# Query projection from the keys' normalized blocks, with six staging buffers, in a transformer layer on eight cores

## The chip, the cores and the metric

The kernel runs as one program on all 8 cores of a Trainium2 chip. The metric is the device time of the slowest core in microseconds. There are four sequences, and two cores share one: each takes every other chunk of 128 positions as its queries, 2048 in all, and computes the keys and values of all 4096 positions for itself. Cores do not talk to each other.

A core has TensorE (PE, matrix products into PSUM), VectorE (DVE), ScalarE (ACT), GpSimd (POOL) and SyncE (SP), which here only issues DMA transfers, one after the other, each after the semaphores that it waits for. Transfers issued by POOL go on a queue of their own.

## The reference, cut to what matters

```python
x = x + attention(layernorm(x), Wqk, bqk, Wv, bv)     # 4 x 4096 x 1024, 16 heads of 64, causal
x = x + ffn(layernorm(x))                             # ternary weights, 1024 -> 4096 -> 4096 -> 4096 -> 1024
# attention: qk = xn @ Wqk + bqk; v = xn @ Wv + bv; softmax(q k^T / 8, causal) v
# ffn: h = silu(x w1 s1) * (x w2 s2); h = gelu(h h1 sh1); h = gelu(h h2 sh2); h w3 s3
```

The layer norm has no weights, so the same normalized rows feed the projections of queries, keys and values.

## The kernel before

The path used is `_build_ternary`. A first stage projects keys, queries and values; the feed-forward follows in four blocks of 512 queries. Attention is cut into four groups of 512 queries: group 0 runs between the slots of the first stage, groups 1 to 3 between those of the first three feed-forward blocks.

**Order of the first stage.** `SEQ` (line 1022) lists twelve blocks of 512 rows: A blocks are keys and values of four chunks (two pairs), B blocks are queries. The order is A0, A1, B0, A2 to A7, B1, B2, B3. Work is counted in slots of eight products into one PSUM bank: an A block has 8 key slots (lines 1439 to 1442) and 8 value slots (1457 to 1461), a B block 8 query slots; 160 slots in all (`GA`). Each product has 512 columns. Every block, A or B, is loaded from HBM as 2 MB (`x_load`, line 1155), its statistics are taken on VectorE (1553, 1554), its rows scaled on ScalarE (`ln_tile`, 1900), transposed on TensorE (1408) and copied back by VectorE (1576). The blocks take turns in two buffers.

**A key or query slot.** ScalarE adds the bias and writes bf16 into one of three staging buffers `kst` (1926); it waits first until the store of three slots earlier has landed. VectorE multiplies the staged tile with the sum in PSUM (`square`, 1587), and TensorE adds the squares up over a head's columns (`lengths`, 1415), one slot later; from their maxima a bound for the softmax is made. SyncE stores the tile to HBM (1227): 128 KB, keys in runs of 512 bytes, queries of 1 KB.

**A value slot.** VectorE adds the bias into `vst` (1645); after the eighth, SyncE stores all of it, 1040 KB (1240). There is one such buffer.

**SyncE's queue** runs through the slots in order: for each, the loads and stores of attention due there (`attention`, 1197), then the slot's store. A block's x load stands behind the store of key slot 5 and waits for the scaling of the block whose buffer it takes. After the last slot come the feed-forward's weights through a ring of nine buffers (1277).

**POOL** loads the projection weights through four buffers and casts them to bf16, 24 pieces of 512 KB (1312 to 1319): keys first, then values, then queries. After that it forms sums of the feed-forward weights, 72 jobs (1331 to 1336), which go back to HBM.

**Attention in the first stage.** 66 steps of group 0 stand at fixed slots, from slot 47 on, over 88 slots (`want`, 1109). A step is scores on TensorE (1387), exponentials on ScalarE (1880) and, two steps on, value products (1360). When a head ends, VectorE divides and adds it to the residual (`head_out`, 1632), and the next head's value products wait for that. Heads' keys, queries and values are loaded by SyncE two heads ahead.

**The feed-forward** of a block has 32 slot pairs on w1 and w2 (1492), two layers of 16 pairs with seven products each of 256 columns (1473), and the output (1529). VectorE forms sums between them (`sums`, 1709 to 1714).

Of the kernel before, what the change touches and what calls it, by code (L numbers as in the profile page):

```python
# [23 lines left out]
NS = 9  # L24
NXS = 2
# [819 lines left out]
def _build_ternary():  # L845
# [48 lines left out]
    qn = sb("qn", [16, 4], F32)  # L894
# [18 lines left out]
    stg = [sb(f"stg{i}", [128, 8, 128], F32, es_s) for i in range(4)]  # L913
# [17 lines left out]
    kst = [sb(f"kst{i}", [128, 512], BF16, es_a) for i in range(3)]  # L931
# [41 lines left out]
    s_stg = [sem(f"stg{i}") for i in range(4)]  # L973
    s_x = [sem(f"x{i}") for i in range(2)]
    s_kout = [sem(f"kout{i}") for i in range(3)]
# [25 lines left out]
    s_m2 = sem("m2")  # L1001
# [20 lines left out]
    SEQ = [("A", 0), ("A", 1), ("B", 0)] + [("A", a) for a in range(2, 8)] + [("B", b) for b in range(1, 4)]  # L1022
    NSEQ = 12
    A_SLOT = [0]
    for kind, _ in SEQ:
        A_SLOT.append(A_SLOT[-1] + (16 if kind == "A" else 8))
    GA = A_SLOT[-1]

    def k_ord(i, kc):
        return i * 8 + kc  # L1030

    def place(i, t):

        return 128 * ((0, 2, 1, 3)[t] if i < NSEQ and SEQ[i][0] == "A" else t)
# [96 lines left out]
    LOAD_K_AT.setdefault(43, []).extend([0, 1])  # L1131
    LOAD_V_AT.setdefault(43, []).extend([0, 1])
# [8 lines left out]
    def kout_wait(g, idx):  # L1141

        g.wait_ge(s_kout[idx % 3], 16 * (idx // 3 + 1))


    def sync_prog(g):
        def x_load(n):
            if n == 12:
# [3 lines left out]
            else:  # L1152
                kind, r = SEQ[n]
                src = (x_kv if kind == "A" else x_q)[r * 512:(r + 1) * 512, :]
            g.dma_start(out=xbuf[n % 2][:], in_=src.rearrange("(t p) d -> p t d", p=128)).then_inc(s_x[n % 2], 16)

        def stored(H):

            if H in (0, 16, 32):
                last = {0: 2, 16: 9, 32: 11}[H]  # L1160
                for kc in (5, 6, 7):
                    kout_wait(g, k_ord(last, kc))
                g.wait_ge(s_vout, 16 * (2 if H == 0 else 8))
# [51 lines left out]
        n = 0  # L1215
        for i, (kind, r) in enumerate(SEQ):
            for kc in range(8):
                attention(n)
                idx = k_ord(i, kc)
                g.wait_ge(s_fa, idx + 1)  # L1220
                if kind == "A":

                    dst = k_sp[kc * 128:(kc + 1) * 128, :, 2 * r:2 * r + 2, :].rearrange("d e n k -> d e (n k)")
                    src = kst[idx % 3][:].rearrange("d (e x) -> d e x", e=2)
                else:
                    dst, src = q_sp[kc * 128:(kc + 1) * 128, r * 512:(r + 1) * 512], kst[idx % 3][:]
                g.dma_start(out=dst, in_=src).then_inc(s_kout[idx % 3], 16)
                if i == 0 and kc == 1:
                    g.wait_ge(s_lnap, 4)
                    x_load(2)  # L1230
                if kc == 5 and i + 3 <= 12:
                    g.wait_ge(s_lnap, 4 * (i + 2))
                    x_load(i + 3)
                n += 1
            if kind == "A":
                for _ in range(8):
                    attention(n)
                    n += 1
                g.wait_ge(s_fd, n)
# [865 lines left out]
```

## Time and profile before

| | |
|---|---|
| median of 3 runs | 3234.64 us (3211.95 to 3243.19) |
| the profiled execution | 3214.71 us |
| its span, core 5, the slowest | 3213.2 us |
| spans of the eight cores | 3170.2 to 3213.2 us |
| busy: PE, DVE, ACT, POOL | 92%, 41%, 38%, 23% |
| moved by DMA | 532.06 MB, mean 166 GB/s |
| first stage, core 5 | 0 to 602.9 us |
| chain that ended last, by engine | PE 81%, DMA 7%, DVE 6% |

How to read it: times are microseconds from the span's start, on core 5 unless another is named. A group of equal instructions is given with its count (x8), its time from first start to last end, and in brackets how long the engine had been idle and what ended that. Products are pipelined, so the start of the next group says more of a group's cost than its own end. The granted clock is a share of 2.4 GHz. "To landing" is the time from a transfer's issue until all of it has arrived.

### The profile page before, as it was taken

To read this page: it belongs to the slowest core of one execution; us is meant where nothing else is said; L and a number is where in the kernel's file an instruction comes from. 1 tells how busy PE (TensorE), PEld (TensorE's weight loads), DVE (VectorE), ACT (ScalarE), POOL (GpSimd) and SP (SyncE) were. 2 spreads that over 40 slices of the span, in tenths; PEclk is the share of its full clock that TensorE was granted. 3 is DMA by queue.
4 is the path that set the end of the run, shared out by engine and by line. 5 is a ranking of instruction groups with operands and counts; after the bars stand their busy time and mean duration, and the time that the engine had idled before them with its cause. 6 is when DMAs were issued, how large, how long until landed. Compare 5 with 4: busy or idle time off the path is not lost.

```text
span 3213.2 us, 67607 instructions; the slowest of 8 cores (3170.2 to 3213.2 us)
## 1 busy us (share of the span) xinstructions
PE 2952.3 (92%) x25058; PEld 2069.0 (64%) x25058; DVE 1321.8 (41%) x3114; ACT 1234.5 (38%) x1213; POOL 724.6 (23%) x484
## 2 busy tenths in 40 slices
PE   3877858788899999999999999999999999999999
PEld 1333423335788885458888864478878864688885
DVE  3444435686533334543333335433323345433334
ACT  1233433323444441445555524556656621111110
POOL 5789878999500000000000000000000000000000
PEclk8998989899999999999999999999999999999999
DMA  9887897657766666345555574355555453355555
GB/s 256 194 204 218 198 186 203 191 171 207 196 161 159 163 160 202 119 111 163 156 149 156 157 215 137 88 144 156 156 150 156 137 186 119 114 152 148 153 151 178
DMA packets 307342, 532.06 MB, mean 166 GB/s; under 512 B 30672, under 2 KB 112848, under 8 KB 307024
## 3 DMA queue, kind: packets, MB, share of 16 engines
q1 hardware_dynamic: 282832, 439.63, 50.5%
q0 software_dynamic: 24192, 88.09, 9.3%
q8 instruction: 211, 3.46, 0.5%
q14 instruction: 107, 0.88, 0.1%
HBM read 451.98 MB, written 75.63 MB: 164 GB/s over the span
## 4 chain that ended last, share of the span: by engine, by line
PE 81%; DMA 7%; DVE 6%; issue 2%; ACT 2%; SPq 1%; DVEq 0%; POOL 0%; ACTq 0%; POOLq 0%
PE pf L1473 49%; PE pf L1492 12%; PE pf L1529 5%; PE psc L1387 4%; PE pav L1360 4%; DMA k_sp<-kst 3%; PE pf L1440 3%; PE pf L1458 3%; DVE opnd L1709 2%; DMA q_sp<-kst 1%; DMA ring<-yc 1%; DVE opnd L1712 1%; ACT kst L1926 1%; DMA xbuf<-x_kv 1%; PE pt L1408 1%
## 5 line engine op out<-in xcount | busy, mean ns | idle before, releaser
L1473 PE MATMUL pf<-opnd,ring 128*128 128x256 bf16 x14336 | 1611.9, 273 | 13.5 <-DVE u L1779 11.2
L1473 PEld LDWEIGHTS pf<-opnd,ring 128*128 128x128 fp8e4 x14336 | 1386.4, 98 | 258.1 <-issue 97.7
L1875 ACT ACTIVATE ptb<-psc,mb 128x2048 bf16<-128x2048 f32 x192 | 378.1, 1969 | 310.0 <-PE psc L1387 309.1
L1492 PE MATMUL pf<-xn_fm,ring 128*128 128x512 bf16 x2048 | 468.9, 387 | 21.7 <-DVE th L1741 18.3
L1492 PEld LDWEIGHTS pf<-xn_fm,ring 128*128 128x128 fp8e4 x2048 | 197.7, 99 | 284.8 <-issue 67.9
L1880 ACT ACTIVATE ptb<-psc,mb 128x1024 bf16<-128x1024 f32 (+3 forms) x256 | 193.1, 793 | 282.1 <-PE psc L1387 281.2
L1360 PE MATMUL pav<-vb,ptb 128*128 128x65 bf16 x4352 | 193.0, 194 | 82.6 <-DVE xs L1632 69.9
L1360 PEld LDWEIGHTS pav<-vb,ptb 128*128 128x128 bf16 x4352 | 179.5, 98 | 122.6 <-issue 99.3
L1529 PE MATMUL pf<-ring,opnd 128*128 128x512 fp8e4 x896 | 201.0, 385 | 13.3 <-DMA ring<-yc 13.3
L1440 PE MATMUL pf<-xn_fm,wqk_bf 128*128 128x512 bf16 x768 | 203.2, 414 | 10.7 <-DVE xn_fm L1576 10.7
L1952 ACT ACTIVATE opnd<-cc,c_sh 128x512 bf16<-128x512 f32 x128 | 92.7, 724 | 295.9 <-DVE cc L1783 294.8
L1972 ACT ACTIVATE th<-pf,s1h 128x512 f32<-128x512 f32 x128 | 88.2, 689 | 296.2 <-PE pf L1492 294.5
L1387 PE MATMUL psc<-qb,kb 64*128 64x512 bf16 (+3 forms) x1280 | 179.8, 351 | 7.4 <-ACT ptb L1875 7.4
L1529 PEld LDWEIGHTS pf<-ring,opnd 128*128 128x128 bf16 x896 | 87.9, 99 | 119.6 <-issue 20.9
L1587 DVE SCALAR_TENSOR_TENSOR ksq<-pf,bqk_c,kst 128x512 bf16<-128x512 f32 x96 | 71.9, 750 | 203.8 <-ACT kst L1926 203.1
L1331 POOL TENSOR_TENSOR qsum<-qin 128x1024 fp8e4<-128x1024 fp8e4 x72 | 145.4, 2019 | 39.8 <-DMA qin<-hq 39.1
L1926 ACT ACTIVATE kst<-pf,bqk_c 128x512 bf16<-128x512 f32 x96 | 66.0, 689 | 229.5 <-PE pf L1440 136.6
L1336 POOL TENSOR_TENSOR qsum<-qin,qsum 128x1024 fp8e4<-128x1024 fp8e4 x72 | 145.7, 2023 | 10.3
L1440 PEld LDWEIGHTS pf<-xn_fm,wqk_bf 128*128 128x128 bf16 x768 | 76.3, 105 | 108.3 <-issue 44.0
L1332 POOL TENSOR_TENSOR qsum<-qin 128x1024 fp8e4<-128x1024 fp8e4 x72 | 145.1, 2015 | 0.0
L1334 POOL TENSOR_TENSOR qsum<-qsum,qin 128x1024 fp8e4<-128x1024 fp8e4 x72 | 144.6, 2008 | 0.0
L1746 DVE SCALAR_TENSOR_TENSOR opnd<-pf,s,th 128x512 bf16<-128x512 f32 x128 | 96.1, 751 | 105.4 <-PE pf L1492 103.0
(86 smaller groups left out, 2219.4 us busy)
## 6 DMA issues: line engine op xcount, KB each, us to landing
ring<-hc SPq DMA_DIRECT2D x512, 256.0 KB, 3.7
ring<-hq SPq DMA_DIRECT2D x384, 256.0 KB, 3.4
qin<-hq POOLq DMA_DIRECT2D x64, 512.0 KB, 7.6
hc<-qsum POOLq DMA_DIRECT2D x64, 512.0 KB, 5.2
ring<-w SPq DMA_DIRECT2D x128, 256.0 KB, 3.0
xbuf<-x_kv SPq DMA_DIRECT2D x8, 2048.0 KB, 14.1
ring<-yc SPq DMA_DIRECT2D x64, 256.0 KB, 4.3
ring<-yq SPq DMA_DIRECT2D x48, 256.0 KB, 3.8
```

Of the source, the lines that this page charges most:

```text
L1331: g.tensor_tensor(q[:, 0, :], w[:, 2, :], w[:, 3, :], ALU.add, saturate=False).then_inc(s_qs, 1)
L1332: g.tensor_tensor(q[:, 2, :], w[:, 0, :], w[:, 2, :], ALU.subtract, saturate=False)
L1334: g.tensor_tensor(q[:, 1, :], q[:, 0, :], w[:, 0, :], ALU.subtract, saturate=False).then_inc(s_qs, 1)
L1336: g.tensor_tensor(q[:, 3, :], w[:, 1, :], q[:, 1, :], ALU.subtract, saturate=False).then_inc(s_qsum, 1)
L1360: ins = g.matmul(pav[:, t * 65:t * 65 + 65], buf[:, c0:c0 + 128], vb[H % 2][:, 2 * pr + e, :], start=(pr == 0 and e == 0 and t == 0), stop ...
L1387: ins = g.matmul(psc[:, c0 + e * 512 + off:c0 + e * 512 + 512], kb[H % 2][e * 64:e * 64 + 64, pr * 128:(pr + 1) * 128], qb[H % 2][e * 64:e ...
L1440: ins = g.matmul(pf[n % 3][:], wqk_bf[:, ic, col0 + kc * 128:col0 + (kc + 1) * 128], xn[:, ic, :], start=(ic == 0), stop=(ic == 7))
L1473: ins = g.matmul(pf[n % 3][:, 0:256], ring[r % NS][:, k * 128:(k + 1) * 128], opnd[:, slot(m, k), :], start=(k == 0), stop=(k == 15))
L1492: ins = g.matmul(pf[n % 3][:], ring[r % NS][:, (j * 8 + ic) * 128:(j * 8 + ic + 1) * 128], xn_fm0[:, ic, :], start=(ic == 0), stop=(ic == 7))
L1529: ins = g.matmul(pf[n % 3][:], T0[:, slot(m, k), tp * 128:tp * 128 + 128], ring[r % NS][:, (k % 4) * 512:(k % 4) * 512 + 512], start=(k == ...
L1875: g.activation(buf[:], psc[:], AF.Exp, scale=0.125, bias=bias).then_inc(s_exp, 1)
L1880: ins = g.activation(buf[:, ui * 1024:ui * 1024 + 1024].rearrange("p (e q) -> p e q", e=2)[:, :, off:512], psc[:, c0:c0 + 1024].rearrange( ...
```

## The change

- The twelve blocks become eight. Each core's copy of x is reordered by the host so that its own chunk is the first of every pair; the mask of the second core is swapped to match. A block's chunks are placed so that its two own chunks are the first 256 columns, and the queries are projected from those: 8 query slots of 256 columns in each block.
- `PROJ` gives the slots: keys, values, queries in blocks 0 to 6, keys, queries, values in block 7; 192 in all. Query tiles are stored as 128 x 256, in runs of 512 bytes. The x load of the queries is gone from this stage; attention still reads `x_q` for the residual.
- Six staging buffers `kst` in place of three.
- Each x load is four transfers with a semaphore each, and statistics wait for their own tile.
- The loads of the projection weights go from POOL's queue to SyncE's, through eight buffers: the first eight between the x loads of blocks 0 and 1, eight more after that, and the last eight one behind each key store of block 0.
- The fourth x load is issued in block 0, ahead of its value slots; the x load for the feed-forward at key slot 2 of block 7.
- The 66 attention steps start at slot 54 and are spread over 108 slots.
- Maxima of the lengths are taken one slot later, and query maxima are combined by pairs of blocks.

```diff
+NK = 6
...
-    stg = [sb(f"stg{i}", [128, 8, 128], F32, es_s) for i in range(4)]
+    stg = [sb(f"stg{i}", [128, 8, 128], F32, es_s) for i in range(8)]
...
-    kst = [sb(f"kst{i}", [128, 512], BF16, es_a) for i in range(3)]
+    kst = [sb(f"kst{i}", [128, 512], BF16, es_a) for i in range(NK)]
...
-    SEQ = [("A", 0), ("A", 1), ("B", 0)] + [("A", a) for a in range(2, 8)] + [("B", b) for b in range(1, 4)]
-    NSEQ = 12
...
+    NSEQ = 8
+    PROJ = []
+    for i in range(NSEQ):
+        PROJ += [(i, part, c) for part in ("KVQ" if i + 1 < NSEQ else "KQV") for c in range(8)]
+    GA = len(PROJ)
...
-                want = 47 + i * 88 // n
+                want = 54 + i * 108 // n
...
+            for t in range(4):
+                g.dma_start(out=xbuf[n % 2][:, t, :], in_=src[t * 128:(t + 1) * 128, :]).then_inc(s_x[n % 2][t], 16)
+
+        def stage(j):
...
+            if j >= 8:
+                g.wait_ge(s_cast, j - 7)
+            g.dma_start(out=stg[j % 8][:], in_=src).then_inc(s_stg[j % 8], 16)
...
         x_load(0)
-        g.wait_ge(s_cast, 5)
+        for j in range(8):
+            stage(j)
         x_load(1)
         g.dma_start(out=bvb[:], in_=bvb_d).then_inc(s_cst2, 16)
+        for j in range(8, 16):
+            stage(j)
...
+        for n, (i, part, c) in enumerate(PROJ):
+            attention(n)
+            if part != "V":
+                idx = KQ_ORD[n]
                 g.wait_ge(s_fa, idx + 1)
...
-                    dst, src = q_sp[kc * 128:(kc + 1) * 128, r * 512:(r + 1) * 512], kst[idx % 3][:]
+                    dst, src = q_sp[c * 128:(c + 1) * 128, i * 256:(i + 1) * 256], kst[idx % NK][:, 0:256]
+                g.dma_start(out=dst, in_=src).then_inc(s_kout[idx % NK], 16)
+            elif c == 7:
+                g.wait_ge(s_fd, n + 1)
+                g.dma_start(out=v_sp[:, :, i * 4:i * 4 + 4, :].rearrange("h p c x -> p h (c x)"),
                             in_=vst[:].rearrange("p h c x -> p h (c x)")).then_inc(s_vout, 16)
+            if i == 0 and part == "K":
+                stage(16 + c)
+
+            if (i, part, c) == (0, "K", 1):
+                g.wait_ge(s_lnap, 4)
+                x_load(2)
+            if (i, part, c) == (0, "V", 0) or (1 <= i <= 4 and part == "K" and c == 5):
+                g.wait_ge(s_lnap, 4 * (i + 2))
+                x_load(i + 3)
+            if (i, part, c) == (7, "K", 2):
+                x_load(NSEQ)
...
-        for j in range(4):
-            g.dma_start(out=stg[j][:], in_=stage_src(j)).then_inc(s_stg[j], 16)
         for j in range(24):
-            g.wait_ge(s_stg[j % 4], 16 * (j // 4 + 1))
-            g.tensor_copy(stage_dst(j), stg[j % 4][:]).then_inc(s_cast, 1)
...
+            g.wait_ge(s_stg[j % 8], 16 * (j // 8 + 1))
+            g.tensor_copy(stage_dst(j), stg[j % 8][:]).then_inc(s_cast, 1)
...
+                col0, w = (1024 + c * 128, 512) if part == "K" else (c * 128, 256)
+                for ic in range(8):
+                    ins = g.matmul(pf[n % 3][:, 0:w], wqk_bf[:, ic, col0:col0 + 128], xn[:, ic, 0:w],
+                                   start=(ic == 0), stop=(ic == 7))
+            ins.then_inc(s_fmm, 1)
+            if n - 1 in KQ_ORD:
+                lengths(n - 1)
+            if part == "V" and c % 2 == 1:
+                tile_transposes(i + 1, c // 2, xn_tm[(i + 1) % 2])
...
+            if i <= 5 and (part == "K" and c >= 4):
+                tile_stats(i + 2, c - 4, xbuf[i % 2])
...
+            if i == 7 and part == "Q" and c >= 4:
+                tile_stats(NSEQ, c - 4, xbuf[0])
...
-        g.wait_ge(s_vout, 16 * 8)
+        for idx in range(16 * NSEQ - NK, 16 * NSEQ):
+            kout_wait(g, idx)
+        g.wait_ge(s_vout, 16 * NSEQ)
...
-                if idx >= 3:
-                    kout_wait(g, idx - 3)
...
+                if idx >= NK:
+                    kout_wait(g, idx - NK)
+                    g.wait_ge(s_fd, KQ[idx - NK] + 1)
+                g.activation(kst[idx % NK][:, 0:w], pf[n % 3][:, 0:w], AF.Identity,
+                             bias=bqk_c[:, col:col + 1]).then_inc(s_fa, 1)
...
-        per_core = [{"mk": np.ascontiguousarray(np.stack(m, axis=1))} for m in ((hmat, none), (one, hmat))]
+        per_core = [{"mk": np.ascontiguousarray(np.stack(m, axis=1))} for m in ((hmat, none), (hmat, one))]
...
+            m["x_kv"] = np.ascontiguousarray(xb.reshape(16, 2, 128, D)[:, [cp, 1 - cp]].reshape(S, D))
```

## Rows read from the trace of the kernel before

**Rows 1.** By stretch: PE, PEld, DVE, ACT, POOL busy (x count), clock, DMA share, GB/s.

```profile
36.00:99.00 63.00, 37.78 (x168) 16.11 (x166) 24.95 (x49) 10.41 (x14) 36.64 (x34) 0.81 0.85 246
99.00:139.00 40.00, 33.57 (x168) 15.42 (x168) 19.96 (x36) 10.22 (x13) 35.96 (x24) 0.96 0.88 211
...
284.00:340.00 56.00, 43.41 (x281) 20.42 (x279) 26.18 (x53) 22.05 (x27) 50.32 (x33) 0.91 0.85 217
...
450.00:500.00 50.00, 30.34 (x182) 13.80 (x181) 17.53 (x37) 16.06 (x21) 39.25 (x26) 0.80 0.89 183
```

**Rows 2.** Waits, 0 to 600 us: total us, times, longest.

```profile
ACT kst L1926 <- DMA k_sp<-kst: 64.4, 10, 13.3
```

**Rows 3.** Timeline of SyncE's queue: start us, us.

```profile
282.90 0.36 SPq L1240 DMA_DIRECT2D v_sp<-vst  x1
287.09 0.60 SPq L1227 DMA_DIRECT2D k_sp<-kst  x1
```

**Rows 4.** Timeline of ScalarE, the fourth key slot of that block.

```profile
298.10 0.69 ACT L1926 ACTIVATE kst<-pf,bqk_c 128x512 bf16<-128x512 f32 x1 [4.17 <-DMA k_sp<-kst]
```

**Rows 5.** Timeline of TensorE in that block.

```profile
284.23 1.90 PE L1440 MATMUL pf<-xn_fm,wqk_bf 128*128 128x512 bf16 x8
...
286.62 1.90 PE L1440 MATMUL pf<-xn_fm,wqk_bf 128*128 128x512 bf16 x8
...
300.92 0.60 PE L1360 MATMUL pav<-vb,ptb 128*128 128x65 bf16 x8 [7.10 <-DVE xs L1632]
...
301.99 3.29 PE L1440 MATMUL pf<-xn_fm,wqk_bf 128*128 128x512 bf16 x8
```

**Rows 6.** DMA issues: count, KB each, median us to landing.

```profile
xbuf<-x_kv SPq DMA_DIRECT2D x8, 2048.0 KB, 14.1
...
v_sp<-vst SPq DMA_DIRECT2D x8, 1040.0 KB, 14.3
```

**Rows 7.** Timeline of TensorE, no attention: key slots, then value slots.

```profile
119.84 1.89 PE L1440 MATMUL pf<-xn_fm,wqk_bf 128*128 128x512 bf16 x8
...
121.78 1.89 PE L1458 MATMUL pf<-wv_bf,xn_fm 128*128 128x512 bf16 x8
...
129.98 3.62 PE L1458 MATMUL pf<-wv_bf,xn_fm 128*128 128x512 bf16 x16
...
133.88 3.62 PE L1458 MATMUL pf<-wv_bf,xn_fm 128*128 128x512 bf16 x16
```

**Rows 8.** Products of 256 columns: the page's weight loads, then TensorE's timeline.

```profile
L1473 PEld LDWEIGHTS pf<-opnd,ring 128*128 128x128 fp8e4 x14336 | 1386.4, 98 | 258.1 <-issue 97.7
...
786.01 7.16 PE L1473 MATMUL pf<-opnd,ring 128*128 128x256 bf16 x64
```

**Rows 9.** Timeline of POOL: the last weight cast.

```profile
80.63 1.04 POOL L1316 CAST wqk_bf<-stg 128x1024 bf16<-128x1024 f32 x1 [0.73 <-DMA stg<-wqk]
```

**Rows 10.** Timeline of TensorE: the feed-forward starts.

```profile
602.88 9.88 PE L1492 MATMUL pf<-xn_fm,ring 128*128 128x512 bf16 x32 [3.36 <-DMA ring<-w]
```

**Rows 11.** The page, 40 slices of 80 us: POOL.

```profile
POOL 5789878999500000000000000000000000000000
```

**Rows 12.** Timeline of VectorE: first copy of a pair, three of 24 pairs.

```profile
785.22 0.42 DVE L1762 COPY m1s<-pf 128x256 f32<-128x256 f32 x1 [1.25 <-PE pf L1473]
...
856.52 0.42 DVE L1762 COPY m1s<-pf 128x256 f32<-128x256 f32 x1 [1.25 <-PE pf L1473]
...
968.33 0.43 DVE L1762 COPY m1s<-pf 128x256 f32<-128x256 f32 x1 [1.26 <-PE pf L1473]
```

**Rows 13.** Line 1709: ns min/median/max, first and last start.

```profile
L1709 DVE TENSOR_TENSOR opnd<-opnd x192: 283/291/6808, 617.2 to 3161.4; 128x256 bf16<-128x256 bf16 x192
```

**Rows 14.** Lines 1492 and 1529 on core 1, then 1529 on core 5.

```profile
L1492 PE MATMUL pf<-xn_fm,ring x2048: 376/379/634, 571.3 to 2723.9; 128*128 128x512 bf16 x187
...
L1529 PE MATMUL pf<-ring,opnd x896: 376/379/634, 1190.2 to 3164.9; 128*128 128x512 fp8e4 x180
...
L1529 PE MATMUL pf<-ring,opnd x896: 376/379/634, 1230.2 to 3207.9; 128*128 128x512 fp8e4 x180
```

More of the change, by code:

```diff
@@ L893, in _build_ternary @@
     kn = sb("kn", [16, 8], F32)
-    qn = sb("qn", [16, 4], F32)
+    qn = sb("qn", [16, 8], F32)
+    qn4 = [sb(f"qn4_{i}", [16, 4], F32) for i in range(2)]
     kmax = [sb(f"kmax{i}", [16, 1], F32) for i in range(2)]
@@ L972, in _build_ternary @@
     s_cst2 = sem("cst2")
-    s_stg = [sem(f"stg{i}") for i in range(4)]
-    s_x = [sem(f"x{i}") for i in range(2)]
-    s_kout = [sem(f"kout{i}") for i in range(3)]
+    s_stg = [sem(f"stg{i}") for i in range(8)]
+    s_x = [[sem(f"x{i}_{t}") for t in range(4)] for i in range(2)]
+    s_kout = [sem(f"kout{i}") for i in range(NK)]
     s_vout = sem("vout")
@@ L1019, in _build_ternary, with n_kind @@
     s_hev = sem("hev")
-    SEQ = [("A", 0), ("A", 1), ("B", 0)] + [("A", a) for a in range(2, 8)] + [("B", b) for b in range(1, 4)]
-    NSEQ = 12
[L1024 to L1030, printed above, removed]
+    NSEQ = 8
[3 more added lines that the diff above has]
+    GA = len(PROJ)
+    PROJ_AT = {key: n for n, key in enumerate(PROJ)}
+    KQ = [n for n, (_, part, _) in enumerate(PROJ) if part != "V"]
+    KQ_ORD = {n: idx for idx, n in enumerate(KQ)}
+    def n_kind(n):
+        return PROJ[n][1], PROJ[n][2]
     def place(i, t):
-        return 128 * ((0, 2, 1, 3)[t] if i < NSEQ and SEQ[i][0] == "A" else t)
+        return 128 * ((0, 2, 1, 3)[t] if i < NSEQ else t)
     PROD = ((0, 0), (1, 1), (4, 5), (3, 4), (2, 7), (5, 6), (6, 3))
@@ new lines, in tensor_prog @@
+            if part == "K" and c == 0:
+                g.wait_ge(s_trdv, 4 * (i + 1))
+            if (i, part, c) == (2, "K", 4):
+                bounds(0)
+            attention(n)
+            wait_read(g, n - 3)
+            if i == 0:
+                g.wait_ge(s_cast, {"K": c + 1, "V": 12 + 4 * (c % 2), "Q": 17 + c}[part])
+            if part == "V":
+                t, half = c // 2, c % 2
+                for ic in range(8):
+                    ins = g.matmul(pf[n % 3][:], xn[:, ic, place(i, t):place(i, t) + 128],
+                                   wv_bf[:, ic, half * 512:(half + 1) * 512], start=(ic == 0), stop=(ic == 7))
+            else:
+                col0, w = (1024 + c * 128, 512) if part == "K" else (c * 128, 256)
+                for ic in range(8):
+                    ins = g.matmul(pf[n % 3][:, 0:w], wqk_bf[:, ic, col0:col0 + 128], xn[:, ic, 0:w],
+                                   start=(ic == 0), stop=(ic == 7))
@@ L1577, in tile_copy, with square @@
                           ).then_inc(s_trdv, 1)
-        def square(i, kc, n):
-            idx = k_ord(i, kc)
-            kind = SEQ[i][0]
-            col = kc + 8 if kind == "A" else kc
+        def square(n):
+            idx = KQ_ORD[n]
+            kind, c = n_kind(n)
+            col, w = (c + 8, 512) if kind == "K" else (c, 256)
             g.wait_ge(s_fa, idx + 1)
@@ L1639, in attention, with value_tile @@
                 head_out(H)
-        def value_tile(i, t, half, n):
+        def value_tile(n):
+            i, _, c = PROJ[n]
+            t, half = c // 2, c % 2
             g.wait_ge(s_fmm, n + 1)
-            if t == 0 and half == 0 and SEQ[i][1] >= 1:
-                g.wait_ge(s_vout, 16 * SEQ[i][1])
+            if c == 0 and i >= 1:
+                g.wait_ge(s_vout, 16 * i)
             g.tensor_tensor(vst[:, half * 8:half * 8 + 8, t, 0:64],
@@ L1696, in vector_prog @@
                 g.tensor_mul(s12[:], s1h[:], scc["s2"][:])
-            if kind == "A":
-                for t in range(4):
-                    for half in range(2):
-                        attention(n)
-                        value_tile(i, t, half, n)
-                        n += 1
-                    tile_copy(i + 1, t, xn_fm[(i + 1) % 2])
         def sums(opnd, k):
```

245 lines of the change are left out of this document (95 added, 150 removed).

## The prediction

> **What bounds the kernel now.** I read the busy time by stretch first, to find where TensorE is not the limit. From the feed-forward's start at 602.9 us [rows 10] TensorE is nearly always busy; before it, it is not. A block of keys with attention beside it takes 56 us and keeps TensorE busy for 43, with VectorE at 26, ScalarE at 22 and the DMA engines at 0.85 [rows 1]: no engine is full, so something in the order of the work is late. The waits say what: ScalarE stood 64.4 us for key stores to free a staging buffer [rows 2]. One block shows the sequence. The store of the values, 1040 KB, leaves SyncE's queue at 282.90, the next block's first key store at 287.09 behind it [rows 3]. A value store lands 14.3 us after its issue [rows 6], so about 297.2. The fourth key slot needs the first slot's buffer; ScalarE gets it at 298.10 [rows 4]. Meanwhile VectorE waits for that staged key, the finished head waits behind VectorE's square, and TensorE stands 7.10 us; its next eight products take 3.29 us where the block's first took 1.90 [rows 5], the granted clock having fallen towards the lower of its two levels, 1.2 and 2.4 GHz. So a block loses some 8.5 us where three buffers meet one store. The stretch ends at 602.9, and that is the time that the change can move.
>
> **What it removes.** The four query blocks go: 16 tiles of normalization (load, statistics, scaling, transposes, copy), 8 MB in 16 tile-sized pieces, and their stalls. The 32 query slots of 512 columns become 64 of 256. That adds 256 products, 256 weight loads, 32 evictions, 32 squares and 32 stores, and keeps the columns streamed. 64 products of 256 columns take about 7.1 us, 0.111 us each, with a weight load of 98 ns in each [rows 8], so half-wide products cost half, and a slot's eight cost 0.89 us. A rule speaks against this: the Trainium skill, "TensorE: Matmul & The Clock Gate", section "The mechanism", says that a weight load overlaps products in flight only where its row group differs. By it the 256 extra loads would stand in the open and add 256 x 98 ns = 25 us; the rows just named show them hidden, and the sum has nothing for them.
>
> **The slots.** Without attention a key slot with its length product takes 121.78 - 119.84 = 1.94 us, two value slots with a tile's transposes 133.88 - 129.98 = 3.90 us [rows 7]. Eight key slots make 15.5 us, eight value slots 15.6, together 31.1. A query slot lies between TensorE's own 0.89 + 0.11 = 1.0 us and a key slot's 1.94, since its length product waits for ScalarE and VectorE; their work on it is halved too, so I take 1.15, near the lower end: 9.2 us for eight. An attention step costs 286.62 - 284.23 - 1.73 = 0.66 us, where 1.73 is eight ninths of 1.94 [rows 5, 7]. The block from 284 has 12 steps (three heads): 31.1 + 7.9 of work, 8.5 of the stall, so 8.5 of its 56 remain for the three heads' other waits, 2.8 each; I keep that price.
>
> **Six buffers.** The value store now stands ahead of the query stores of its own block, not of key stores. It is issued some 1.5 us after the last value product and lands 14.3 us later; query slot 6 needs slot 0's buffer, whose store is behind it, so ScalarE gets it 16 us after the value slots. Six narrow slots last 6 x 1.15 = 7 us without attention, 10 with it: the three extra buffers are spent on slots half as long, and a stall remains. I take 17.5 us for the query phase. Its bounds are 13 (no wait, with steps) and 22 (landing at 19 us, the longest that three buffers' waits of 13.3 us [rows 2] after 6 us of slots imply). One slower slot at the lower clock adds 1.5.
>
> **Startup.** The weight loads leave POOL's queue for SyncE's, where each from the ninth on waits for a cast, and the key stores, the x loads and the head loads queue behind them. POOL sheds 24 issues; SyncE takes them, and each x load becomes four: some 50 more issues at 0.4 to 0.6 us [rows 3], 25 us in 500 of a queue that mostly waits, so I cost them at nothing; were SyncE always late, they would be on the path. The bytes stay: by the last weight cast, 81.7 us [rows 9], 24 x 512 KB of weights, three x loads, the bias and eight key stores have moved, 19,970 KB or 244 KB/us. In the changed kernel the fourth x load and the first value store follow on that queue before query store 0: with POOL's first loads 24,100 KB, so 99 us, and the block with its queries ends at 102. Bounds: 84 (only the last cast counts) and 110 (both transfers in series at 14.1 and 14.3 us after 81 [rows 6]). Before, block 0 ended at 99 without queries [rows 1]. The split x loads let statistics start earlier; that is hidden by the weights, and worth nothing here.
>
> **The sum.** Block 0 ends at 102. Block 1: 31.1 + 17.5 + 1.5 = 50. Block 2, six steps and 1.5 heads in its key and value slots: 31.1 + 4 + 4.2 + 17.5 + 1.5 = 58. Blocks 3 to 6, 9.8 steps and 2.45 heads there: 31.1 + 6.5 + 6.9 + 17.5 + 1.5 = 63.5 each, 254. Block 7, whose queries come before its values and carry four statistics: 15.5 + 9.2 + 2.7 + 15.6 = 43. Together 507. Then a wait that the change adds: the last value store goes out just ahead of the feed-forward's first weights on the same queue, and VectorE waits for it too. It costs 1.5 + 14.3 + 2 = 18 us, against 3.36 us of such waiting now [rows 10]; bounds 5 and 24. The feed-forward starts at 525 where it was 603: 78 us won.
>
> **What is given back.** POOL's weight sums run until about 850 us [rows 11] and the change leaves them there, as the casts end at the same time. While they run, line 1709 takes up to 6.8 us against a median of 0.29 [rows 13], and the feed-forward's pairs come every (856.52 - 785.22)/4 = 17.8 us; after, every (968.33 - 856.52)/8 = 14.0 [rows 12]. An overlap 78 us longer holds 4.4 pairs at 3.8 us: 17 us at most. At least it is nothing: core 1 starts this stage 31.6 us before core 5 and reaches line 1529 40 us before it [rows 10, 14]. I take 9, between the two, as neither row is nearer.
>
> So 69 us leave the profiled execution: 3214.7 becomes 3145.7. The median of the runs, 3234.64, is 1.0062 of the profiled time; on that footing the forecast is **3165 us**.
>
> **Rivals.** *The query phase does not wait.* If the value store lands within the slots, each of six phases falls to 12 us and the lower clock goes: 6 x 7 = 42 more, 4 given back, so 3214.7 - 107 = 3107.7, or 3127. For it: the store's median holds contention that a shorter stage may lack. Against: the same store, and smaller query rows behind it. Chance 0.14. *The x load ends up ahead of the value store in every block*, as forecast for block 0, because SyncE, which waits in order for heads and casts, reaches it late. Then 14 us more in each of six blocks, 84: 3145.7 + 84 = 3230, or 3250: no change. For it: SyncE's queue is one line. Against: the x load is issued at the sixth key slot, 20 us ahead, and lands in 14.1 [rows 6]. Chance 0.12. *Slower: the DMA engines set the stage.* Without POOL's sums the changed stage moves 62,100 KB, before 70,300; the sums add 96 KB/us from 82 us on. Before, that is (70,300 - 7,900)/602.9 + 96 = 199.6 KB/us; at that rate the changed stage ends at 54,200/103.6 = 523 us, where my sum has it, so there is no slack to beat it by much. The stretch 450 to 500 moved 183 GB/s, 179 KB/us, at a share of 0.89 [rows 1]. At that rate it ends at 54,200/83 = 653 us, 50 later than now: 3265, or 3285. It decides below 186 GB/s. For it: query rows shrink from 1 KB to 512 bytes. Against: those are 4 of 100 MB, and the stretch from 99 to 139 moved 211 GB/s at 0.88. Chance 0.06. The forecast has 0.68.
>
> **Numbers.** Within the forecast the query phases move it by 27 us either way, block 0 by 18 down and 8 up, the overlap by 9. These ends, some of them together, give 3116 to 3208; the range, 3110 to 3213, holds the forecast and most of the first rival. This measurement tells about 1% from no change, so faster means below 3202: nearly all of the forecast (0.66), the first rival (0.14) and the edge of the second (0.03) make 0.83; same 0.11, slower 0.06.
>
> **What will show it.** Line 1440's last product near 490 and line 1492's first near 525; a block near 63 us; value stores followed by ScalarE waiting for a query store in slots 6 and 7, not in key slots; a wait of some 15 us for ring weights before line 1492; pairs at 17.8 us until about 850. It is wrong if query slots take near 1.9 us, if blocks lose time to SyncE's order, or if the DMA share rises while the rate falls.

## The result, and the profile after

The changed kernel takes 3194.22 us against 3225.95 us for the kernel before, measured together. The ratio is **0.9878, 95% interval 0.9848 to 0.9908**: faster by 1.2%, some 39 us. The forecast was 3165 us; on the footing of the 3234.64 us that it started from, the ratio gives 3195 us, inside the range and 30 us above the forecast. So a little over half of the 69 us that were predicted is there.

Both medians count executions in which one half of the cores ran slower at a lower clock and the ratio leaves these out, and as the profiled executions of the changed kernel and e2 (cores 4 to 7) and of e5 (cores 0 to 3) are of this kind, every boundary here is the mean of cores 0 to 3 (of cores 4 to 7 for e5). Rows are of core 2 unless another is named.

| mean of cores 0 to 3, us | before | after |
|---|---|---|
| first product of the feed-forward | 589.2 | 552.7 |
| from there to the first product of its layers | 163.1 | 164.3 |
| the two layers | 454.0 | 462.8 |
| span | 3186.4 | 3157.6 |

The first stage is 36.5 us shorter, where 78 were forecast; the layers are 8.8 us longer, where 9 were forecast. On these four cores the two profiled executions lie 28.8 us apart; no trace shows the other 10 us that the ratio gives. Line numbers moved: 1440 is 1456 now, 1926 is 1929, 1492 is 1489, 1473 is 1470.

The waits of core 2 up to 570 us (total us, times, longest) show what became of [rows 2].

```profile
ACT kst L1929 <- DMA q_sp<-kst: 42.1, 10, 9.2
...
DVE stats L1549 <- DMA xbuf<-x_kv: 26.0, 6, 19.5
...
ACT kst L1929 <- DMA k_sp<-kst: 13.6, 3, 8.9
PE pf L1489 <- DMA ring<-w: 12.2, 1, 12.2
```

The wait for key stores has all but gone, and the one for query stores has grown: ten times, some four us each. The feed-forward's first weights are waited for longer than in [rows 10], and one wait of 19.5 us for an x load stands in block 0. Block 2's query phase shows the first of them, in timelines of SyncE, ScalarE and TensorE (start us, us, engine, line, operation, count, idle before and its releaser).

```profile
204.34 0.38 SPq L1251 DMA_DIRECT2D v_sp<-vst  x1
205.54 4.77 SPq L1248 DMA_DIRECT2D q_sp<-kst  x2
...
212.89 0.47 ACT L1929 ACTIVATE kst<-pf,bqk_c 128x256 bf16<-128x256 f32 x1 [0.51 <-PE pf L1456]
...
220.34 0.47 ACT L1929 ACTIVATE kst<-pf,bqk_c 128x256 bf16<-128x256 f32 x1 [4.52 <-DMA q_sp<-kst]
...
210.66 1.05 PE L1456 MATMUL pf<-xn_fm,wqk_bf 128*128 128x256 bf16 x8
211.54 0.27 PE L1428 MATMUL pn<-ksq,ohm 128*128 128x256 bf16 x1
...
221.62 0.37 PE L1428 MATMUL pn<-ksq,ohm 128*128 128x256 bf16 x1 [4.68 <-DVE ksq L1583]
...
223.10 3.19 PE L1456 MATMUL pf<-xn_fm,wqk_bf 128*128 128x512 bf16 x7 [0.33 <-issue]
```

The value store leaves at 204.34, the query stores behind it; query slot 5 is evicted at 212.89 and slot 6, the first whose buffer has to come back, at 220.34. TensorE stands 4.68 us for the squares, and its next group takes 3.19 us where 1.89 is usual: the granted clock was 0.50 from 223 to 226 us, the lower of its two levels, 1.2 and 2.4 GHz. These rows also price half-wide products: eight of 256 columns begin at 210.66 and the next group at 211.54, 0.88 us later.

Block 0 is where the changed kernel differs most. Timelines of SyncE, ScalarE and VectorE:

```profile
4.20 19.08 SPq L1174 DMA_DIRECT2D stg<-wqk  x8
...
29.26 19.82 SPq L1174 DMA_DIRECT2D stg<-wv  x8
...
53.19 0.62 SPq L1248 DMA_DIRECT2D k_sp<-kst  x1
...
56.25 3.89 SPq L1162 DMA_DIRECT2D xbuf<-x_kv  x4
...
56.87 0.69 ACT L1929 ACTIVATE kst<-pf,bqk_c 128x512 bf16<-128x512 f32 x1 [8.89 <-DMA k_sp<-kst]
...
64.39 0.69 DVE L1549 BATCH_NORM_STATS2 stats<-xbuf 128x6 f32<-128x512 f32 x1 [19.45 <-DMA xbuf<-x_kv]
```

The first key tile was staged at 29.92, but its store is issued at 53.19, behind sixteen weight pieces and the second x load. The third x load follows at 56.25, and its statistics, which stand among the key slots in VectorE's program, hold the squares for 19.45 us. The handover to the feed-forward, in timelines of SyncE and TensorE:

```profile
531.65 0.37 SPq L1251 DMA_DIRECT2D v_sp<-vst  x1
532.07 21.23 SPq L1299 DMA_DIRECT2D ring<-w  x11
...
543.38 1.44 PE L1489 MATMUL pf<-xn_fm,ring 128*128 128x512 bf16 x3 [12.16 <-DMA ring<-w]
```

### The profile page after: what moved, and what is told of

Its sections match the earlier page's. It is cut to its first block, busy times and chain, and to the rows that moved or that the text cites. A ratio compares the mean times of both kernels' runs of the same rounds, so it can differ in the third digit from the quotient of the medians.

```text
span 3277.6 us, 68153 instructions; the slowest of 8 cores (3146.8 to 3277.6 us)
## 1 busy us (share of the span) xinstructions
PE 3028.6 (92%) x25218; PEld 2125.0 (65%) x25218; DVE 1299.9 (40%) x3080; ACT 1219.9 (37%) x1223; POOL 703.6 (21%) x460
## 4 chain that ended last, share of the span: by engine, by line
PE 82%; DMA 6%; DVE 6%; SPq 2%; issue 2%; ACT 1%; DVEq 0%; ACTq 0%
PE pf L1470 50%; PE pf L1489 11%; PE pf L1526 6%; PE psc L1397 4%; PE pav L1370 4%; DMA q_sp<-kst 3%; PE pf L1451 3%; PE pf L1456 3%; DVE opnd L1715 2%; SPq L1174 1%; DVE opnd L1718 1%; DMA ring<-yc 1%; DMA qb<-q_sp 1%; PE pt L1418 1%; ACT kst L1929 1%
## 5 line engine op out<-in xcount | busy, mean ns | idle before, releaser
L1470 PE MATMUL pf<-opnd,ring 128*128 128x256 bf16 x14336 | 1686.5, 281 | 8.8 <-DVE u L1784 6.4
L1470 PEld LDWEIGHTS pf<-opnd,ring 128*128 128x128 fp8e4 x14336 | 1423.2, 101 | 291.3 <-issue 93.0
L1885 ACT ACTIVATE ptb<-psc,mb 128x1024 bf16<-128x1024 f32 (+3 forms) x256 | 192.7, 791 | 250.1 <-PE psc L1397 248.6
L1526 PE MATMUL pf<-ring,opnd 128*128 128x512 fp8e4 x896 | 210.7, 398 | 15.1 <-DMA ring<-yc 15.1
L1958 ACT ACTIVATE opnd<-cc,c_sh 128x512 bf16<-128x512 f32 x128 | 92.4, 722 | 346.9 <-DVE cc L1788 345.8
L1456 PE MATMUL pf<-xn_fm,wqk_bf 128*128 128x256 bf16 (+1 forms) x1024 | 210.6, 355 | 1.1 <-DVE xn_fm L1572 1.0
L1929 ACT ACTIVATE kst<-pf,bqk_c 128x256 bf16<-128x256 f32 (+1 forms) x128 | 73.8, 580 | 245.3 <-PE pf L1456 166.6
L1583 DVE SCALAR_TENSOR_TENSOR ksq<-pf,bqk_c,kst 128x256 bf16<-128x256 f32 (+1 forms) x128 | 78.3, 615 | 213.6 <-ACT kst L1929 210.1
L1456 PEld LDWEIGHTS pf<-xn_fm,wqk_bf 128*128 128x128 bf16 x1024 | 100.1, 103 | 82.9 <-issue 36.8
L1961 ACT ACTIVATE opnd<-cc,c_sh 128x512 bf16<-128x512 f32 x128 | 91.0, 711 | 130.2 <-DVE cc L1796 130.2
```

What stands on the lines that cost most here:

```text
L1456: ins = g.matmul(pf[n % 3][:, 0:w], wqk_bf[:, ic, col0:col0 + 128], xn[:, ic, 0:w], start=(ic == 0), stop=(ic == 7))
L1470: ins = g.matmul(pf[n % 3][:, 0:256], ring[r % NS][:, k * 128:(k + 1) * 128], opnd[:, slot(m, k), :], start=(k == 0), stop=(k == 15))
L1526: ins = g.matmul(pf[n % 3][:], T0[:, slot(m, k), tp * 128:tp * 128 + 128], ring[r % NS][:, (k % 4) * 512:(k % 4) * 512 + 512], start=(k == ...
L1885: ins = g.activation(buf[:, ui * 1024:ui * 1024 + 1024].rearrange("p (e q) -> p e q", e=2)[:, :, off:512], psc[:, c0:c0 + 1024].rearrange( ...
```

## The experiments

Twelve kernels ran. "Start" is the first product of the feed-forward. The two halves of the cores in one execution differ by up to 15 us in it (e11: 533.2 and 518.5), so a smaller difference between two profiles is not told apart by this number alone. Where the ratio is none, only the start and the rows are read.

| kernel | ratio to before, 95% interval | start, us |
|---|---|---|
| before | 1 | 589.2 |
| changed | 0.9878 [0.9848, 0.9908] | 552.7 |
| e1 changed, three buffers | 1.0071 [1.0030, 1.0113] | 627.1 |
| e2 changed, own query buffers | 0.9871 [0.9831, 0.9911] | 557.5 |
| e3 before, six buffers | 0.9828 [0.9742, 0.9914] | 544.4 |
| e4 changed, value store halved | 0.9814 [0.9730, 0.9897] | 544.2 |
| e5 changed, other order in block 0 | none | 546.5 |
| e6 changed, handover | 0.9861 [0.9832, 0.9889] | 552.8 |
| e7 e4, e5 and e6 | 0.9831 [0.9788, 0.9873] | 532.4 |
| e8 changed, short sums | none | 606.0 |
| e9 changed, sums held | none | 532.7 |
| e10 e7 and more | 0.9776 [0.9742, 0.9810] | 515.8 |
| e11 e4 and e6 | 0.9803 [0.9771, 0.9835] | 533.2 |
| e12 e3, value store halved | 0.9825 [0.9785, 0.9864] | 529.8 |

**e1 and e3: the two parts of the change apart.** The first pair of lines is e1's, against the changed kernel; the second is e3's, against the kernel before.

```diff
-NK = 6
+NK = 3
...
-    kst = [sb(f"kst{i}", [128, 512], BF16, es_a) for i in range(3)]
+    kst = [sb(f"kst{i}", [128, 512], BF16, es_a) for i in range(6)]
```

> The changed kernel with three staging buffers instead of six, all else kept. Theory A (a staging buffer waits for a store that is queued behind the value store): the wait moves from query slot 6 to query slot 3, a query phase lasts about 22 us instead of 17, seven of them 33 us; the feed-forward starts about 586 us instead of 553 (mean of cores 0 to 3), ratio to the kernel before about 0.998. Theory B (the DMA engines' rate sets the first stage, at a share of 0.85): the wait is only counted elsewhere, the start stays near 553 and the ratio near 0.988.

> The kernel before with six staging buffers and nothing else of the change. Theory A: in the old order six full-width slots of 2.1 us cover most of the value store's 14 us, so the stall of some 8 us per key block falls to 1 or 2; with the waits in the query blocks about 45 us, the feed-forward starts near 545 instead of 589 (mean of cores 0 to 3), ratio about 0.986: the buffers alone would give as much as the whole change. Theory B: within 10 us of the kernel before, ratio 0.997 to 1.000.

The waits up to 620 us, of e1:

```profile
ACT kst L1929 <- DMA q_sp<-kst: 109.3, 21, 14.5
ACT kst L1929 <- DMA k_sp<-kst: 39.2, 7, 24.0
```

and of e3:

```profile
ACT kst L1926 <- DMA q_sp<-kst: 6.1, 1, 6.1
ACT kst L1926 <- DMA k_sp<-kst: 5.9, 3, 3.1
```

The four kernels make a square. Three buffers: the new order costs 0.7%. Six buffers: the old order stands at 0.9828, the new at 0.9878, with intervals that overlap. So the buffers alone give about as much as the whole change, as far as these intervals tell, and the new order needs them to break even: in e1 ScalarE waits 109.3 us for query stores, where the value store stands ahead of slots half as long. With the old order six buffers leave 12 us of waits for stores altogether. Both theories' numbers for e1 were too low; e3 came out as theory A had it.

**e2: eight narrow buffers for queries, three for keys.**

```diff
+    qst = [sb(f"qst{i}", [128, 256], BF16, es_a) for i in range(8)]
...
+        if part == "K":
+            return kst[(8 * i + c) % 3], s_kout[(8 * i + c) % 3]
+        return qst[c], s_qo[c]
```

> The changed kernel with eight half-width buffers for the queries and three for the keys, so that no query slot needs a buffer of its own block. Theory A: the wait of 5 to 9 us in query slot 6 goes, a query phase lasts 11 to 12 us instead of 17, seven phases give 35 to 40 us; key slot 3 waits little, as the value store has landed by then; the feed-forward starts near 515, ratio about 0.976. Theory B: the wait turns up in key slots 0 to 3 or at head loads, the start stays within 10 us of 553, ratio 0.985 to 0.988.

No query slot waits for a store any more; ScalarE now waits 58.3 us for key stores. Block 2, timelines of ScalarE and SyncE:

```profile
167.15 0.69 ACT L1947 ACTIVATE kst<-pf,bqk_c 128x512 bf16<-128x512 f32 x1 [7.43 <-DMA k_sp<-kst]
...
180.89 0.69 ACT L1947 ACTIVATE kst<-pf,bqk_c 128x512 bf16<-128x512 f32 x1 [11.93 <-DMA k_sp<-kst]
...
154.28 0.53 SPq L1263 DMA_DIRECT2D k_sp<-kst  x1
167.00 0.52 SPq L1210 DMA_DIRECT2D kb<-k_sp  x1
...
174.26 1.95 SPq L1263 DMA_DIRECT2D k_sp<-kst  x3
```

SyncE waits from 154.8 to 167.0, before the first heads' loads, until the stores of the blocks so far have landed, then issues eleven loads; the key stores behind them leave at 174.26. Three key buffers do not bridge that. The first rival, a query phase without a wait, came true here, and, as theory B had it, the time went to the next place where three buffers meet one queue.

**e4: the value store in two halves.** The value slots go by halves of the heads, and each half is stored when it is done.

```diff
-            elif c == 7:
+            elif c in (3, 7):
...
+                g.dma_start(out=v_sp[h0:h0 + 8, :, i * 4:i * 4 + 4, :].rearrange("h p c x -> p h (c x)"),
+                            in_=vst[:, h0:h0 + 8].rearrange("p h c x -> p h (c x)")).then_inc(s_vout, 16)
```

> The changed kernel with the value slots in the order of the heads' halves (four tiles of heads 0 to 7, then four of heads 8 to 15) and the value store in two transfers of 520 KB, the first after value slot 3. Theory A: what is left in the queue ahead of the query stores lands some 6 us earlier, the wait in query slot 6 goes in most of seven phases, and the wait for the first feed-forward weights is 5 us shorter: 40 to 45 us, start near 510, ratio about 0.975. Theory B: the same bytes in runs of 520 bytes, start within 10 us of 553, ratio 0.985 to 0.988.

ScalarE's wait for query stores falls from 42.1 to 23.6 us, the query phases of blocks 1 to 6 (first to last eviction) from 15.0 to 12.7 us in the mean. The ratio lies below the changed kernel's with an interval that overlaps it: the direction fits, the size is not settled by this run alone. A's 40 us did not come: the start moves by 8.5 us, within B's ten.

**e8 and e9: more traffic and less.** In e8 each sum of POOL takes 64 columns instead of 1024 (the rest is left out), so that its transfers come as fast as they can; in e9 POOL waits for the stage's end. The first two lines are e8's, one of its four sums; the last is e9's.

```diff
-            g.tensor_tensor(q[:, 0, :], w[:, 2, :], w[:, 3, :], ALU.add, saturate=False).then_inc(s_qs, 1)
+            g.tensor_tensor(q[:, 0, 0:64], w[:, 2, 0:64], w[:, 3, 0:64], ALU.add, saturate=False).then_inc(s_qs, 1)
...
+        g.wait_ge(s_fmm, GA)
```

> The changed kernel with each of POOL's four sums of a job formed over 64 columns in place of 1024; 15 of 16 parts of the weight sums are left out, the transfers stay. Theory A (what is given back comes from POOL's sums, which slow VectorE while they run): the layers of the first feed-forward block take 32 pairs of 14.0 us, 448 us, against 462.9 in the mean of cores 0 to 3, and the first stage ends 5 to 15 us earlier, as the head switches wait for VectorE. Theory B (it comes from the transfers): the layers stay within 5 us of 462.9.

> The changed kernel with POOL's weight sums held back until the last product of the first stage, so that no transfer of theirs runs beside it. With short sums those transfers ran denser, the value store landed in 23.1 us in place of 14.0 (core 0), and line 1489's successor started 53 us later. Theory A (the transfers of the sums lengthen the landing of each value store, and so the waits behind it): the value store lands in 9 us or less, ScalarE's wait for query stores, 34 to 42 us in the changed kernel, falls under 10, and line 1489 starts at 505 to 525 us in the mean of cores 0 to 3, against 552.7. Theory B (the waits come from the order on SyncE's queue, whatever the traffic): the start stays at 540 to 555. In both, the feed-forward behind it pays for the held sums, and the whole is slower than the changed kernel.

For each: the stretch 100 to 500 (PE, PEld, DVE, ACT, POOL busy, clock, DMA share, GB/s), the value store in it (count, KB, median us to landing), and the wait up to 620 us. The changed kernel:

```profile
100.00:500.00 400.00, 322.32 (x2085) 168.46 (x2116) 174.25 (x351) 152.27 (x212) 352.67 (x227) 0.93 0.79 194
...
v_sp<-vst SPq DMA_DIRECT2D x6, 1040.0 KB, 12.1
```

Short sums, e8:

```profile
100.00:500.00 400.00, 305.09 (x1982) 157.31 (x1982) 152.48 (x335) 143.21 (x197) 164.04 (x384) 0.88 0.96 250
...
v_sp<-vst SPq DMA_DIRECT2D x6, 1040.0 KB, 20.6
...
ACT kst L1932 <- DMA q_sp<-kst: 87.3, 9, 18.5
```

Sums held, e9:

```profile
100.00:500.00 400.00, 325.24 (x2130) 171.94 (x2161) 166.95 (x361) 154.32 (x217) 0.00 (x0) 0.93 0.50 97
...
v_sp<-vst SPq DMA_DIRECT2D x6, 1040.0 KB, 15.5
...
ACT kst L1930 <- DMA q_sp<-kst: 37.2, 6, 8.9
```

More traffic does what theory A says: the share rises to 0.96, the store lands in 20.6 us, the wait doubles, the stage ends 53 us later. Less traffic does not: at half the rate the store still takes 15.5 us and the wait stays at 37.2. Over cores 0 to 3 the store's medians are 12.1 to 14.7 us in the changed kernel and 12.9 to 15.5 in e9, so at these shares the other traffic does not lengthen it; on that theory A of e9 fell (B's start of 540 to 555 missed too), and the 20 us that e9's start gained came from elsewhere. In e8 the way from the feed-forward's first product to the layers takes 127.3 us and the layers 447.5, against 164.3 and 462.8: the sums cost what runs beside them 52 us there, but packed into the stage they cost it 53. Whether operations or transfers cost the layers their time, e8 can't tell, as its last sum ends at 552 to 585 us, ahead of the feed-forward on every core. So theory A's 448 us for the layers came without showing its cause, and its earlier end of the stage did not come. Both kernels come to the output's first product at the same time, 1180 us.

Of e9's 20 us the key phases of the eight blocks give 17 (first to last eviction, 187.7 us together in the changed kernel, 171.0 here). Core 0 of the changed kernel, block 1, shows why, in timelines of VectorE and POOL; behind them stands the same operation's row in e8, core 0 (count, ns min/median/max):

```profile
115.22 4.38 DVE L1566 SCALAR_TENSOR_TENSOR nb<-mv,rstd 128x4 f32<-128x4 f32 x1
...
115.60 2.02 POOL L1342 TENSOR_TENSOR qsum<-qin 128x1024 fp8e4<-128x1024 fp8e4 x1
117.56 2.01 POOL L1344 TENSOR_TENSOR qsum<-qsum,qin 128x1024 fp8e4<-128x1024 fp8e4 x1
```

```profile
L1569 DVE SCALAR_TENSOR_TENSOR nb<-mv,rstd x9: 161/162/974, 17.3 to 596.0; 128x4 f32<-128x4 f32 x9
```

Four elements a row take 4.38 us here beside two of POOL's sums, and 0.16 us in the median and 0.97 at most where the sums are short, in spite of e8's traffic. ScalarE's scaling waits for them, and its next key eviction and VectorE's square behind that. The key phase of block 1 takes 18.5 us in the changed kernel, 14.7 with the sums held and 14.8 with short sums: in this block it is the sums' operations, not their transfers, that lengthen it. The Trainium skill, "SBUF — State Buffer", section "Who interferes with whom", says that a VectorE instruction with two inputs in SBUF contends with a GpSimd instruction that reads SBUF, and calls the ports that they share an exclusive lock. The trace agrees on who waits; here the 4.38 us last through two sums.

**e5: another order in block 0.**

```diff
-        for j in range(8, 16):
-            stage(j)
...
+            if i == 0 and part == "K" and c < 4:
+                stage(8 + 2 * c)
+                stage(9 + 2 * c)
...
+            if (i, part, c) == (0, "V", 3):
                 g.wait_ge(s_lnap, 4)
                 x_load(2)
...
+            if (i, part, c) == (0, "Q", 7) or (1 <= i <= 4 and part == "K" and c == 5):
```

> The changed kernel with another order on SyncE's queue in block 0: two pieces of the value weights behind each of key stores 0 to 3, four pieces of the query weights behind key stores 4 to 7 and four behind value slots 0 to 3, the third x load behind value slot 3 with its statistics at query slots 4 to 7, and the fourth x load behind the last query store. In the changed kernel the first key slot of block 1 is evicted at 110.9 us (mean of cores 0 to 3) and line 1489 starts at 552.7. Theory A (block 0 is late because SyncE's queue, a line of waits, brings the first key store and the third x load late): block 1 starts at 95 to 97, line 1489's products 14 us earlier, the ratio to the kernel before 0.984. Theory B (the bytes of block 0 at the rate of the DMA engines set its end): block 1 starts at 108 to 112 as now, ratio 0.988.

Block 1's first key eviction comes at 102.1 us, against 110.9. The last key tile of block 0 is staged at 51.16 on core 6, where core 2 of the changed kernel had it at 70.68, and query slot 6 now waits 12.50 us for its buffer. So the key slots gain some 20 us, and the block 9 of A's 14.

That does not refute B. The edit also takes the fourth x load out of block 0, from ahead of the value store to behind the last query store: 2 MB, an estimated 9 us at the rate of these rows. They are the stretches up to block 1's first key eviction, of the changed kernel (core 2), e5 (core 6) and e10 below (core 0), in the form of [rows 1]:

```profile
0.00:108.89 108.89, 52.77 (x278) 27.00 (x283) 39.46 (x95) 20.38 (x29) 39.83 (x38) 0.86 0.93 242
0.00:102.73 102.73, 54.92 (x277) 27.66 (x282) 39.81 (x95) 20.27 (x28) 39.47 (x38) 0.90 0.92 235
0.00:89.20 89.20, 54.85 (x289) 27.36 (x290) 35.90 (x87) 20.67 (x28) 26.79 (x30) 0.95 0.98 252
```

The DMA engines are nearly full in all three, so that fewer bytes ahead of block 1 can explain the gain as well as the order of the waits; no run tells the two apart.

**e6: the handover.** The ring's first nine loads go out ahead of block 7's value slots, and `vst` lies under a buffer that the feed-forward writes late.

```diff
+            if (i, part, c) == (7, "V", 0):
+                for r in range(NS):
+                    g.dma_start(out=ring[r][:], in_=ring_src(r)).then_inc(s_ring[r], 16)
...
-        g.wait_ge(s_vout, 16 * NSEQ)
```

> The changed kernel with the feed-forward's first nine ring loads issued ahead of block 7's value slots, and the value buffer placed where the feed-forward writes only later, so that VectorE does not wait for the last value store. In the changed kernel line 1489 starts 18 us after the last value product. Theory A (those 18 us are the wait for that store and the loads behind it, as the prediction has it): the gap falls to 2 to 4 us, line 1489 starts at 537 in the mean of cores 0 to 3, ratio to the kernel before 0.984. Theory B (VectorE and POOL's sums hold the first pairs, so that the time is lost again behind it): the start moves by 15 us but the layers end no earlier, ratio 0.988.

Timeline of TensorE:

```profile
560.96 5.34 PE L1495 MATMUL pf<-xn_fm,ring 128*128 128x512 bf16 x24 [1.31 <-DVE xn_fm L1578]
```

The 12.16 us of waiting are 1.31, and 1.3 on each of the four cores. The expectation's 18 us were the forecast's: in the changed kernel's trace the first product comes 12.0 us after the last value product (mean of cores 0 to 3), in e6 1.8. The start did not move in this execution, as blocks 2, 3, 5 and 6 took longer, and the ratio differs from the changed kernel's by less than the intervals. That the wait goes is shown; what it is worth is not, by this run.

**e7, e11, e10 and e12: put together.**

> The changed kernel with the value store in two halves, the queue's order in block 0 and the handover together; the loads of the next group's first heads are put four slots earlier. Theory A (three separate waits, each on SyncE's queue): the gains add up, 14 of block 0, 15 of the handover and 8 of the query phases, line 1489 starts near 516 in the mean of cores 0 to 3, 6 of 37 us are given back in the layers, ratio to the kernel before 0.976 to 0.978. Theory B (behind the waits the DMA engines' rate sets the stage, about 200 KB/us): the stage ends no earlier than about 530, ratio 0.981 to 0.983 as with the halves alone.

> The changed kernel with the value store in two halves and the handover edit, block 0 left as in the changed kernel. Theory A (separate waits add up): line 1489's successor starts at 530 to 536 us in the mean of cores 0 to 3, against 544.2 with the halves alone, ratio 0.977 to 0.980. Theory B (the slowest core is set by other things than the handover): 0.981 to 0.983. It is the partner of the old order with the same store.

> The kernel with all three edits together once more, and two things further: the third x load behind query store 3 of block 0 and its statistics in block 1's key slots, with the fourth and fifth x loads later by as much, and seven buffers for keys and queries. Theory A (what is left are waits on SyncE's queue): block 1 starts at 92 to 95 us against 101.7, line 1489's successor at 515 against 532 in the mean of cores 0 to 3, ratio to the kernel before 0.975 to 0.978. Theory B (the bytes of the first 120 us and of the stage set it): it is as with the three edits, 0.982 to 0.984.

> The kernel before (separate query blocks) with six buffers and the value store in two halves. Theory A (the query blocks cost more than narrow query slots once no store holds either back: 16 tiles fewer to load, normalize and transpose): it stays at the 0.983 of six buffers alone, line 1492 at 540 to 545 us, and the changed order with halves and handover is faster by 0.4% or more. Theory B (the new order of the queries is worth nothing by itself): both come out within 0.3% of each other.

e10 adds to e7 this order and a seventh buffer:

```diff
+    XL = {(0, "Q", 3): 2, (1, "V", 3): 3, (1, "Q", 7): 4}
...
+            if i == 1 and part == "K" and 2 <= c <= 5:
+                tile_stats(2, c - 2, xbuf[0])
-NK = 6
+NK = 7
```

e7 gained 20 of the 37 us that A wanted at the stage's end; its start and its ratio are those that theory B named. e10 starts block 1 at 88.7 us and the feed-forward at 515.8, as A wanted; its ratio of **0.9776 lies below the interval of the changed kernel**, so it beats both kernels. It gives 9 us back in block 1 (65.3 against 56.3): the fourth x load now leaves there, ahead of the value store's second half, and the last query slot waits 9.0 to 13.6 us for its buffer. e11 and e12, the two orders with halved stores, differ by 0.2% with intervals that overlap. That is theory B: in this pair, where only the new order has the handover edit, its worth by itself is not told from nothing. The old order was not tried with an edit of the startup like e10's.

## Why the prediction came out as it did

Blocks run from first key eviction to first key eviction on ScalarE, in the mean of cores 0 to 3. An eviction comes about 2 us after its products begin, so the first row is high by 2 and the last low by 2.

| us | forecast | changed | e9 | e10 |
|---|---|---|---|---|
| to block 1 | 102 | 110.9 | 106.2 | 88.7 |
| block 1 | 50 | 56.3 | 54.4 | 65.3 |
| block 2 | 58 | 66.3 | 63.1 | 65.1 |
| blocks 3 to 6 | 254 | 255.5 | 248.6 | 241.4 |
| block 7 and handover | 61 | 63.7 | 60.4 | 55.4 |

**What bounds the kernel: right.** Six buffers in the old order take nearly all of the wait of [rows 2] away and 45 us from the stage (e3).

**Half-wide products: right.** Eight take 0.88 us, as [rows 8] gave. By the rule of the Trainium skill, "TensorE: Matmul & The Clock Gate", section "The mechanism", the weight loads would have stood in the open, eight times 98 ns more; the trace disagrees.

**Six buffers: right in place and size.** The wait stands at query slot 6, behind the value store. From a block's first query eviction to the next block's first key eviction blocks 1 to 6 take 19.1 us in the mean; the sum had 17.5 + 1.5. Both rivals on this step failed: the phase does wait, and in blocks 1 to 4 the x load goes out 19 to 30 us ahead of the value store (core 2); only in block 0 does it leave right ahead, at 78.31 and 87.13.

**Startup: the step that failed.** Block 0 ends about 7 us after the forecast 102, inside its bounds. "I cost them at nothing" was said of SyncE's added issues, but sixteen weight pieces hold that queue for 39 us, and the key stores and the third x load behind them set the block's second half. The term's bytes were short as well: up to block 1's first eviction 25,400 KB move at 229 KB/us, by the profile's rates on cores 0 to 3, where the forecast had 24,100 at 244. The end can come earlier (88.7, e10), but e5 and e10 change the order and the bytes together, so which of the two cost the 7 us stays open. The first key product comes at 26.3 us where it was 36.3, and the block still ends late; that fits the split x loads' being worth nothing, but no run has them whole.

**Key phases of blocks 1 and 2: a term mis-sized.** Seven key slots of block 1 were priced at 13.6 us and took 18.5; with the sums held or short, 14.7 and 14.8. In the key and value slots together, first key to first query eviction, blocks 1 and 2 were priced at 31.1 and 39.3 and took 35.5 and 45.0; with the sums held they take 31.8 and 39.3, with short sums 31.8 and 43.4, so in block 2 the transfers have a part too. The prediction read that effect on line 1709 in [rows 13] and used it for the layers only.

**Block 7 and handover: two mis-sized terms that nearly cancel.** For the handover 18 us were put down and some 12 came, as the last value store landed in 11.2 us on core 2. But block 7's value slots, priced at 15.6, took 21 to 25 us on cores 0 to 3, and its key and query slots some 3 us more than their price. In the value slots the statistics stand right ahead of the transposes, and TensorE waits for the scaling (its timeline, core 2):

```profile
517.23 0.67 PE L1418 MATMUL pt<-identb,xn_tm 128*128 128x128 bf16 x8 [4.12 <-ACT xn_tm L1905]
517.69 5.28 PE L1451 MATMUL pf<-wv_bf,xn_fm 128*128 128x512 bf16 x16
```

**The sum's footing: the largest single miss.** Against the forecast start at 525 us the stage came out 27.7 us late. The other 13.7 of the missing 41.5 us are in the 603 it was set against: core 5 [rows 10] was one of the last to start. The mean of its eight cores is 593.9, and of cores 0 to 3 589.2.

**What is given back: right in amount, by luck.** 9 us were taken for 78 us more overlap, and 8.8 came with 36.5. That is the upper bound's price, in which every pair that overlaps pays in full: 36.5/17.8 pairs at 3.8 us make 7.8, by [rows 12]. The other runs do not bear this price out. e10 starts 73 us ahead of the kernel before, where the price gives 15.7, and its layers take 463.0 us, 9.0 more. e12 starts 59 us ahead, where it gives 12.7, and its layers take 458.3, 4.3 more. What a pair pays stays open.

**The slower rival, DMA engines that set the stage,** is not borne out as the kernel stands: half the traffic gains 20 us, 17 of them in the key phases. It has a point in the startup, where core 2's engines are 0.93 busy, and e8 shows what a share of 0.96 does: the stage ends 53 us later.

**What the prediction didn't ask** is whether the new order of the queries has any part in the gain; e3, e11 and e12 could not tell its part from nothing. The prediction counted the removed work, which stood beside waits, and had no case in which the buffers alone do it.

## What to carry to other kernels

A ring of staging buffers covers a store only for as long as its slots last: work that is halved halves the cover, so count buffers in microseconds, ahead of the longest store on the queue. Before a transfer is moved to a queue that stores share, follow that queue alone through the startup, instruction by instruction, and count the bytes ahead of each thing that is waited for. And set a sum against the mean of the cores, not against the one that was late.

## What the runs showed of the hardware

The 1040 KB value store lands in 12 to 16 us whether the DMA engines are busy 0.50 (e9) or 0.79 (the changed kernel) of the time, and in 20.6 us at 0.96 (e8, core 2); halves of 520 KB take 8.4 to 12.5 us (e10). SyncE was held 19.08 us by eight issues of 512 KB in runs of 512 bytes, where the first four x loads, of the same size, took 2.17 us together and those of the second block, behind these pieces, 5.09. And a VectorE operation on four elements per row took 4.38 us beside POOL's sums, and 0.16 us in the median with short sums (e8).
